# Second attention of a fused two-layer kernel: chunks worked by halves of 256 tokens, with a second bf16 state

## The edit

For chunks 1 to 6, scores and causal output are computed within blocks of 256 tokens only. The second 256 tokens take the first 256 through a second state, `Sp2`: the state update is split into U (rows 0 and 1 of x2 and Vp, placed at 18 to 23 of the chunk itself, before O) and T (rows 2 and 3, in the next chunk's odd places). After U, VectorE scales `Tst` and adds, and ScalarE casts it into `Sp2`; after T, VectorE adds without scaling. O's state product is done for each half of 256 columns, from `Sp` or `Sp2`; the first three tiles' first halves are all issued before the wait on `Sp2`. `wo` of windows 3 to 6 is placed about six places earlier.

```diff
+WO_E = (-48, -48, -46, -46, -43, -42, -41, -40)
+HALVED = (1, 2, 3, 4, 5, 6)
+U_AT = (18, 19, 20, 21, 21, 22, 23, 23)
+SP2_AT = (19, 20, 21, 22, 22, 23, 24, 24)
...
-    return base(w) + WO[i] + SH_W[w] if w else WO_0[i]
+    return base(w) + (WO_E if 3 <= w <= 6 else WO)[i] + SH_W[w] if w else WO_0[i]
...
+    if g >= 16 and n in HALVED:
+        first = [("A", n, 1)] if g == 22 else [("V", n, g - 16)] if g < 20 else [("O", n, g - 24)] if g >= 24 else []
+        return keys + first + [("U", n, m) for m in range(8) if g == U_AT[m]] + (
+            [("A", n, 0)] if g == 20 else [])
...
+def key_tiles(n, i):
+
+    return [(i, 256), (i + 2, 512)] if n in HALVED else [(i, 512)]
...
+            def state_half(n, c, h):
+                key, q0, q1 = ("O", n, c), 256 * h, 256 * h + 256
+                bank = r_ring.bank(key)
+                if h == 0:
+                    r_ring.wait_free(t, key)
+                    new_bank(key)
+                for ch in range(NCH):
+                    t.matmul(bank[:, q0:q1], (Sp, Sp2)[h][:, ch, 128 * c:128 * (c + 1)], QmT[:, ch, q0:q1],
+                             start=(ch == 0), stop=False)
+                for i in (2 * h, 2 * h + 1):
+                    mm = t.matmul(bank[:, 128 * i:q1], Vp[i][:, 128 * c:128 * (c + 1)],
+                                  AT[i][:, 128 * i:q1], start=False, stop=(i == 2 * h + 1))
+                if h:
+                    r_ring.fills(mm, key)
+
+            def output_halved(n, c):
+                if c == 0:
+                    t.wait_ge(sp_sb, 8 * n)
+                    r_ring.wait_emptied(t, ("V", n, 0), ("V", n, 1), ("A", n, 0), ("A", n, 1))
+                    for c1 in range(3):
+                        state_half(n, c1, 0)
+                    t.wait_ge(sp2_sb, 8 * n)
+                    r_ring.wait_emptied(t, ("V", n, 2), ("V", n, 3))
+                if c == 2:
+                    state_half(n, 3, 0)
+                state_half(n, c, 1)
...
-                    for m in range(NCH):
-                        mm = t.matmul(bank[:, 128 * i:512], x2T[n % 2][:, m, 128 * i:128 * (i + 1)],
-                                      QmT[:, m, 128 * i:512], start=(m == 0), stop=(m == 7))
+                    for i, q1 in key_tiles(n, i):
+                        for m in range(NCH):
+                            mm = t.matmul(bank[:, 128 * i:q1], x2T[n % 2][:, m, 128 * i:128 * (i + 1)],
+                                          QmT[:, m, 128 * i:q1], start=(m == 0), stop=(m == 7))
...
-                    for i in range(4):
+                    if kind == "U" and m == 0:
+                        r_ring.wait_emptied(t, ("V", n, 0), ("V", n, 1))
+                    rows = (0, 1) if kind == "U" else (2, 3) if n in HALVED else (0, 1, 2, 3)
+                    for i in rows:
                         mm = t.matmul(bank[:], x2[n % 2][i][:, 128 * m:128 * (m + 1)], Vp[i],
-                                      start=(i == 0), stop=(i == 3))
+                                      start=(i == rows[0]), stop=(i == rows[-1]))
...
+                if n in HALVED:
+                    for m in range(8):
+                        if g == SP2_AT[m]:
+                            r_ring.wait_emptied(s, ("U", n, m))
+                            s.activation(Sp2[:, m, :], Tst[:, m, :], AF.Copy).then_inc(sp2_sb, 1)
...
-                elif kind == "T":
+                elif kind in ("T", "U"):
...
+                    elif kind == "T" and n in HALVED:
+                        v.wait_ge(sp2_sb, 8 * (n - 1) + m + 1)
+                        r_ring.empties(v.tensor_tensor(Tst[:, m, :], Tst[:, m, :], bank[:], OP.add), key)
```

More of the change, by code:

```diff
@@ L336, in build_F @@
         Sp = at(o_qm + 16 * KB, 8 * KB).rearrange("p (c f) -> p c f", c=8)
+        Sp2 = at(o_x, 8 * KB).rearrange("p (c f) -> p c f", c=8)
         o_T = take(16 * KB)
@@ L502, in build_F @@
         idx_sb, gm_sb, bsel_sb = map(sem, ("idx_sb", "gm_sb", "bsel_sb"))
-        sp_sb = sem("sp_sb")
+        sp_sb, sp2_sb = sem("sp_sb"), sem("sp2_sb")
         x1T_ld, x2T_ld = map(sem, ("x1T_ld", "x2T_ld"))
@@ L757, in group @@
                         first_o()
+                    return
+                if key[0] == "O" and key[1] in HALVED:
+                    output_halved(key[1], key[2])
                     return
@@ L1271, in group @@
                     r_ring.wait_filled(v, key)
-                    r_ring.empties(v.tensor_tensor(AT[i][:, 128 * i:512], bank[:, 128 * i:512],
-                                                   maskA[:, 0:512 - 128 * i], OP.mult), key)
+                    for i, q1 in key_tiles(n, i):
+                        a = v.tensor_tensor(AT[i][:, 128 * i:q1], bank[:, 128 * i:q1],
+                                            maskA[:, 0:q1 - 128 * i], OP.mult)
+                    r_ring.empties(a, key)
                 elif kind == "O":
@@ L2038, in sp_prog @@
                         if k >= 2 and j == 0:
-                            r_ring.wait_filled(s, ("A", k - 2, 3))
+                            r_ring.wait_filled(s, ("A", k - 2, 1 if k - 2 in HALVED else 3))
                         src = x2[k % 2][j]
@@ L2046, in sp_prog @@
                             ln3_load(j)
+            r_ring.wait_filled(s, ("O", 6, 3))
             for n in range(8):
```

## The computation

```python
# layer 0: x = LN(x + causal softmax attention);  x = LN(x + gated low-rank experts)
Q = X @ W_Q; K = X @ W_K; V = X @ W_V             # X: (4096, 1024) of one batch entry
A = einsum('btc,bsc->bts', Q, K)                  # (4096, 4096)
A = A * D                                         # D[t, s] = 0.99**(t - s) for t >= s, else 0
out = swapaxes(A @ V, -2, -1).reshape(B, T, C)
# then: x = LN(x + out);  x = LN(x + W_down(silu(x W_gate) * (x W_up)))
```

## Baseline

| | before |
|---|---|
| median device time | 972.62 us |
| the profiled execution | 973.34 us |
| its span, slowest core | 971.8 us (cores 968.5 to 971.8) |
| TensorE busy | 950.8 us, 98% of the span |
| TensorE weight loads busy | 459.8 us, 47% |
| VectorE busy | 640.8 us, 66% |
| ScalarE busy | 480.1 us, 49% |
| GpSimd busy | 164.8 us, 17% |
| TensorE in the chain that ended last | 89% |
| granted TensorE clock, mean of a core | 0.995 to 0.998 |

### Profiler output for the unedited kernel

One profiled execution on the slowest core, in us unless ns is written; L12 is line 12 of the kernel. 1 busy time (PEld: TensorE's weight loads), 2 busy tenths in 40 slices (PEclk: granted clock), 3 DMA queues, 4 the chain that ended last, 5 costly groups with the idle time before them and its releaser, 6 DMA issues.

```text
span 971.8 us, 17598 instructions; the slowest of 8 cores (968.5 to 971.8 us)
## 1 busy us (share of the span) xinstructions
PE 950.8 (98%) x5071; PEld 459.8 (47%) x5071; DVE 640.8 (66%) x1150; ACT 480.1 (49%) x799; POOL 164.8 (17%) x214
## 2 busy tenths in 40 slices
PE   8999999999999999999899999999999999999997
PEld 4566445344454545444445444444444444444443
DVE  3253749383846647484677799978777777866665
ACT  3477644565646555454464555554444443223223
POOL 3113610322202333102002121110111100000000
PEclk9999999999999999999999999999999999999999
DMA  9989973637173443834988779998978785244312
GB/s 180 155 119 202 156 168 78 162 63 176 45 118 107 96 115 98 184 94 104 190 196 159 191 128 205 174 177 177 181 131 132 131 141 126 83 151 152 109 65 88
DMA packets 135772, 133.82 MB, mean 138 GB/s; under 512 B 84224, under 2 KB 113024, under 8 KB 132608
## 3 DMA queue, kind: packets, MB, share of 16 engines
q1 hardware_dynamic: 110816, 81.62, 34.0%
q0 software_dynamic: 24720, 50.88, 33.0%
q10 hardware_dynamic: 144, 0.20, 0.1%
HBM read 126.92 MB, written 31.46 MB: 163 GB/s over the span
## 4 chain that ended last, share of the span: by engine, by line
PE 89%; DVE 4%; DMA 2%; issue 2%; ACT 1%; POOL 0%; SPq 0%; DVEq 0%; ACTq 0%; POOLq 0%
PE pb L853 29%; PE pb L915 12%; PE pb L784 12%; PE pb L791 6%; PE pb L817 5%; PE pb L731 4%; PE pb L625 3%; PE pb L798 3%; PE pb L641 3%; PE pb L774 2%; PE pb L555 2%; DMA arena<-xT 2%; PE pb L726 1%; PE pb L716 1%; PE pb L812 1%
## 5 line engine op out<-in xcount | busy, mean ns | idle before, releaser
L853 PE MATMUL pb<-arena 128*128 128x512 f16 x1344 | 290.4, 379 | 0.0
L853 PEld LDWEIGHTS pb<-arena 128*128 128x128 f16 x1344 | 131.4, 98 | 158.4
L915 PE MATMUL pb<-arena 128*128 128x512 f16 (+2 forms) x696 | 145.7, 372 | 1.2 <-ACT arena L1194 1.1
L784 PE MATMUL pb<-arena 128*128 128x512 bf16 x512 | 122.9, 384 | 4.9 <-DMA arena<-arena 2.6
L1906 POOL TENSOR_TENSOR arena<-arena 128x512 f32<-128x512 f32 (+3 forms) x81 | 89.2, 1101 | 153.0 <-ACT arena L1083 150.1
L1257 DVE BATCH_NORM_STATS2 st<-arena 128x6 f32<-128x512 f32 x160 | 102.9, 685 | 10.1 <-DVE arena L1383 2.9
L915 PEld LDWEIGHTS pb<-arena 128*128 128x128 f16 x696 | 67.1, 98 | 79.9 <-issue 2.1
L1083 ACT ACTIVATE arena<-pb 128x512 bf16<-128x512 f32 (+2 forms) x144 | 78.4, 558 | 31.5 <-PE pb L625 20.7
L784 PEld LDWEIGHTS pb<-arena 128*128 128x128 bf16 x512 | 50.3, 99 | 64.7 <-issue 7.9
L1169 ACT ACTIVATE arena<-arena 128x512 f16<-128x512 f32 x72 | 45.2, 628 | 70.1 <-DVE arena L1498 70.1
L1287 DVE SCALAR_TENSOR_TENSOR arena<-arena,pb 128x512 f32<-128x512 f32 x48 | 32.7, 684 | 65.4 <-PE pb L817 62.2
(11 more groups left out here) (193 smaller groups left out, 1207.2 us busy)
## 6 DMA issues: line engine op xcount, KB each, us to landing
arena<-wgu POOLq DMA_DIRECT2D x24, 1024.0 KB, 11.1
arena<-x SPq DMA_DIRECT2D x7, 2048.0 KB, 9.6
x2d<-arena SPq DMA_DIRECT2D x32, 256.0 KB, 2.6
y<-arena SPq DMA_DIRECT2D x15, 512.0 KB, 2.9
arena<-xT POOLq DMA_DIRECT2D x6, 1024.0 KB, 25.4
hsd<-arena SPq DMA_DIRECT2D x12, 512.0 KB, 8.1
arena<-wdT POOLq DMA_DIRECT2D x12, 512.0 KB, 12.1
arena<-hsd SPq DMA_DIRECT2D x8, 768.0 KB, 8.2
```

Of the source, the lines that this page charges most:

```text
L784: mm = t.matmul(bank[:], M_s[:, ch, 128 * m:128 * (m + 1)], x2T[n % 2][:, ch, :], start=(ch == 0), stop=(ch == 7))
L853: mm = t.matmul(pb[bank][:], w[:, m, ch, :], x[:, ch, :], start=(first and ch == 0), stop=(ch == 3), skip_group_check=not first)
L915: mm = t.matmul(pb[bank][:, lo:hi], a[:, i // 2, i % 2, :], b[i][:, lo:hi], start=(first and i == 0), stop=(i == 11), skip_group_check=not ...
```

## Timing with the edit

New time over old: 1.0273, so slower.

The changed kernel took 999.05 us (median of 4; 997.13 to 1000.52) against 972.57 us before: a ratio of 1.0273, 95% interval 1.0251 to 1.0295. It is slower, by 26.5 us. The profiled execution took 999.25 us, its span 997.7 us on core 0; the cores lie between 989.1 and 997.7 us, at mean granted clocks of 0.996 down to 0.988. In some executions the cores of one die ran at a lower granted clock; every ratio here leaves these out, and where all executions of a comparison had it, figures of cores 4 to 7 are given instead.

A forecast was written before the change was run, and what follows sets the result against it. TensorE was taken to bound the kernel where the change acts (busy 344.93 of 348 us). 15.3 us saved, less 0.5 for the state product and 7 of new waits, gave near 8 us gained: 964 us, 957 to 971 eight times in ten.

The forecast's parts named there:

- The columns taken away: Scores and causal output on TensorE: 6,144 matmul columns fewer a chunk, 2.55 us a chunk, 15.3 us over six.
- The 256-column state matmuls: State product as 64 matmuls of 256 columns in place of 32 of 512: 0 to 1 us cost in all.
- New waits of 1 to 2 us a chunk in five chunks and little in chunk 6, 7 us in all: TensorE waits in chunks 1 to 5, with VectorE close to full from added adds and residual halves moved forward: about 7 us.
- The rival named in the prediction: VectorE over 3 us behind per chunk through U adds, TensorE waiting before O: 978 us; no chance of its own given.

## Looking back

### Why the prediction was wrong

The forecast was 964 us (957 to 971) with a chance of 0.02 for slower by over 2%; 999.05 came. The steps:

**The columns taken away: right.** 6,144 of a chunk's columns, 2.55 us a chunk. In the halved kernel the 16 matmuls of 128 columns of a chunk's scores take 0.89 us to the next matmul, 2,048 columns at 0.43 ns, and the stage of Q and T in chunk 3 shrinks from 29.1 to 25.5 us, where half the state update has moved out (16 x 0.216 = 3.5). **The 256-column state matmuls: right.** Eight of 256 columns and the causal pair (256 and 128) follow each other every 1.04 us (core 4 of the changed kernel: 225.74, 226.78, 227.82), for 2,432 columns 0.43 ns each. The Trainium skill, "TensorE: Matmul & The Clock Gate", section "Wait — 56ns, not 53.3ns?", gives a step of the columns at 2.4 GHz and about 2.5 ns for each matmul; by it the ten would take an estimated 1.038 us, and the trace agrees.

**New waits of 1 to 2 us a chunk in five chunks and little in chunk 6, 7 us in all: this step failed, by its size and by its cause.** TensorE's listed waits between 176 and 540 us rose on core 0 from 1.9 to 30.4 us, 2.3 of which had stood just ahead of that stretch before; they are 3.7 to 6.7 us in each of chunks 1 to 5, and 2.4 us in chunk 6. The prediction named the right engine and the right stretch, and then called the placing forward a help for U that only "piles" work ahead. The placing is the dearer part.

**The main cause: the residual halves (`wo`) placed forward, in among the expert halves (`bs`).** They moved by six to nine places, the first from place 14 of a chunk to place 8. With that placing as the only change the kernel took 992.62 us, 18.2 us more than before (ratio 1.0167, 1.0091 to 1.0243); with everything but the placing it took 983.5 us, 9.1 more; together 26.5. In the kernel before, the residual halves stand beside V and A, with V evicted by ScalarE, and VectorE's work hides behind TensorE's. Core 4 of that kernel, 299.7 to 329.7 us (TensorE, its weight loads, VectorE, ScalarE and GpSimd busy, granted clock, DMA share, GB/s):

```profile
299.70:329.70 30.00, 29.79 (x151) 14.49 (x152) 26.65 (x50) 18.15 (x31) 10.40 (x9) 1.00 0.34 62
```

Placed forward, two residual halves come just before two expert halves, twice in a row. One such round is two residual adds (1.4 us), two expert adds (1.3), four statistics (2.6) and a T add (0.7), 6.0 us of VectorE, while TensorE has a Q group (1.73), T (0.86) and at most eight single matmuls (1.7), 4.3 us. Both sets share a ring of two banks, so TensorE can't run ahead and waits at 22 expert halves, 10.6 us as listed. With the norm statistics of both sets reading 32 elements of each 512, which frees VectorE, 9.7 of the placing's 17.3 us went away (cores 4 to 7); about 7.6 stayed. Of these the order in the two-bank ring is the part that was seen: on a core without any wait for the load, ten waits of 4.9 us in all, each behind residual adds before which VectorE had been idle, once for 3.25 us.

**The load of x: not looked at.** The prediction checked the banks and the engines, not the inputs. The residual halves read x, whose buffer is free only when the window before is normalised, and whose load stands behind O's stores and four transposes in one DMA queue. In chunk 2 on core 0 the buffer was free at 238.5 us, the load was issued at 241.76 and landed at 253.07, and the first residual half wanted it at 249.0. Only 3.2 us of this is the queue's order; issued at once, the load would still have come 0.8 us late (an estimate from these rows). VectorE waited 15.1 us in three such waits, and the longest wait of TensorE, 4.48 us, comes of it. How much of the time this is stays open: two ways of loading some 3 us earlier, ahead of the transposes in the same queue and from ScalarE's queue, removed VectorE's wait and made the transposes late instead (34.4 us and 10.0 us of new TensorE waits), so neither isolates it.

**The halves by themselves: a gain eaten by VectorE.** They save 15.3 us of TensorE (2.55 us in each of six chunks) and, with the placing left out, still end 9.1 us slower. The eight U adds a chunk (31.5 us in all) fall among residual adds and statistics, in a stretch where VectorE was nearly full already, and with three banks the U groups (0.43 us of matmuls, 0.68 us of VectorE each) wait: in chunk 3, V and A together take 19.9 us in place of 15.4, where the matmuls moved in and out come to 3.5 - 1.7 = 1.8. With the statistics of the residual halves reading 32 elements of each 512, which is worth nothing in the kernel before (ratio 0.9996), the same kernel fell to 973.25 us. So VectorE's fullness is shown as the cause of about 10 us. Then the median core takes 966.3 us against 970.3 before, a gain of 4.0 us, and only the slowest core ties: in the profiled execution it has a wait of 4.1 us for an expert half behind a late load of x (964.6 us on the core where VectorE's wait for it was short). What further keeps the gain under 15.3 us are small waits, on core 0 5.5 us in V, A and the start of O of chunks 3 to 6, and 2.8 us in chunk 7's Q, where a T group waits 1.1 us for a T add and a Q group 1.7 us for ScalarE's eviction of Q.

**What else was missed: the clock and the short waits.** On core 0 the mean granted clock fell to 0.988, and (1 - 0.988) x 997.7 = 12.0 us of full-speed work went, against 1.9 us on the same core before (0.998). Core 5, whose clock stayed at 0.996, has a span 8.6 us shorter for the same program. After the 4.48 us wait the rows show 1.2 GHz for 3.5 us. The Trainium skill, "TensorE: Matmul & The Clock Gate", section "What's actually happening", says that full speed is not the default state but is released by activity; the trace agrees in direction: 0.50 granted after the wait, 1.00 in the row above, where TensorE had next to none. And a matmul's record lasts 0.379 us where the step is 0.216, so of each wait the first 0.163 us don't show as idle; with some 45 waits that is about 7 us more (an estimate from these rows). On core 0 the terms then nearly close: -15.3 for the columns, 28.5 of listed waits, 7 hidden and 10 of clock are 30 us, and the core's span grew by 29.2 (968.5 to 997.7).

**The rival named in the prediction** (VectorE over 3 us behind in each chunk through the U adds, 978 us) had the right direction and came nearer to the halves' part (983.5 us measured), but again not the placing.

### What to carry to other kernels

Before a group of work is moved to an earlier place, list everything that it needs there: its input's load (when the buffer for it comes free, what stands ahead of it in the queue, how long it takes to land), the ring that it shares, and what VectorE must do between its neighbours; an add that is "off the critical path" in one place sets the pace in another. Taking matmul columns away in exchange for evictions pays only where the evicting engine has gaps in that very stretch, not on average: 2.55 us a chunk were saved, and about 4 us a chunk were lost to waits and clock with the halves alone ((15.3 + 9.1) / 6). When a load is issued sooner, look at what then stands behind it or runs beside it.

### What the runs showed of the hardware

DMA transposes beside a 2 MB load landed late: issued 0.4 us after the load, which went from ScalarE's queue, a transpose landed after 9.7 us, where the median of the same transposes without that was 3.3 us; TensorE waited 10.0 us for them in four waits, so separate queues did not keep them apart. With the load ahead of O's stores and the transposes in one queue it waited 34.4 us in four. A statistics instruction over 32 elements in place of 512 takes 185 ns in place of 685. With many new waits, the longest of 4.5 us, the mean granted clock of core 0 went from 0.998 to 0.988, and cores of one program ended 8.6 us apart. A matmul of 512 columns has a record of 379 ns where the step to the next is 216 ns, so the first 163 ns of a wait do not show as idle time.
